# A graph layer's scatter: groups 128 to 143 of layer 2 taken by sheets instead of gathers

## The diff under test

Sheet 4 grows from 4 segments of two groups to 8, with windows of 8 columns for 7, and a sheet 5 of 4 segments with 56 columns is new. Layer 2 so takes 144 groups by sheets and gathers 247. Its one-hot products, 32 tiles before and 96 now, are spread over 60 groups, not 20. Four blocks of 512 nodes, not three, wait for the last sheet. The edges' rows are prepared for two blocks of 128 groups, since 144 is over 128, and the columns `src_col`, `rel_col` and `ew_col` are cut from 512 groups' to 392 groups' width.

```diff
+    TW = NG + NG % 2
...
-              (48, [(4, 2, 7)])]
+              (48, [(8, 2, 8)]),
+              (56, [(4, 2, 8)])]
...
-    MADE = [[3, 2, 1, 0], [4]]
-    USED = [[3, 2, 1, 0], [3, 2, 1, 0, 4]]
+    MADE = [[3, 2, 1, 0], [4, 5]]
+    USED = [[3, 2, 1, 0], [3, 2, 1, 0, 4, 5]]
...
+    FB = -(-FG // P)
+    FR = [min(P, FG - b * P) for b in range(FB)]
...
-    FRONT_C = [3, 3]
+    FRONT_C = [3, 4]
...
-    HOT_Q = [194, 20]
+    HOT_Q = [194, 60]
...
-        src_col = sb(edges, "src_col", [P, GT * GW], i32)
-        rel_col = sb(edges, "rel_col", [P, GT * GW])
-        ew_col = sb(edges, "ew_col", [P, GT * GW])
+        src_col = sb(edges, "src_col", [P, GT * TW], i32)
+        rel_col = sb(edges, "rel_col", [P, GT * TW])
+        ew_col = sb(edges, "ew_col", [P, GT * TW])
...
-                         for lo in range(0, GB, per) for what in ("src", "ew", "dst")] + [("front", [0, 1])]
+                         for lo in range(0, GB, per) for what in ("src", "ew", "dst")] + [("front", [b]) for b in range(FB)]
...
-                                g.tensor_scalar(past_row, rel_row, win, None, ALU.is_ge).then_inc(idx, 1)
-                                g.scalar_tensor_tensor(key_row, high_row, win, rel_row, ALU.mult, ALU.add).then_inc(idx, 1)
+                                for b in range(FB):
+                                    ins = g.tensor_scalar(past_row[:, b, :], rel_row[:, b, :], win[:, b:b + 1], None, ALU.is_ge)
+                                ins.then_inc(idx, 1)
+                                for b in range(FB):
+                                    ins = g.scalar_tensor_tensor(key_row[:, b, :], high_row[:, b, :], win[:, b:b + 1], rel_row[:, b, :],
+                                                                 ALU.mult, ALU.add)
+                                ins.then_inc(idx, 1)
```

More of the change, by code:

```diff
@@ L64, in build @@
     AW = N + P
-    assert FG <= min(P, NG) and FGL[0] % 4 == 0 and FG % 4 == 0 and NB % 2 == 0 and NB // 2 * W_WIN <= CH
+    assert FB < GB and FGL[0] <= P and FGL[0] % 4 == 0 and FG % 4 == 0 and NB % 2 == 0 and NB // 2 * W_WIN <= CH
     LN_EPS, BN_EPS, FFN_EPS = 1e-5, 1e-5, 1e-3
@@ L216, in first_layer @@
                 src_f, dst_f = in_agg(3), in_agg(4)
-                col_row, rel_row, past_row, key_row, high_row, low_row = (agg[0:FG, 1, i * GE:(i + 1) * GE] for i in range(6))
-                high_i = agg[0:FG, 1, 6 * GE:7 * GE].bitcast(i32)
-                least_row, most_row, base_r, under_row, over_row = (agg[0:1, 1, i * GE:i * GE + GW] for i in range(7, 12))
+                col_row, rel_row, past_row, key_row, high_row, low_row = (
+                    agg[:, 1, i * FB * GE:(i + 1) * FB * GE].rearrange("p (b e) -> p b e", e=GE) for i in range(6))
+                high_i = agg[:, 1, 6 * FB * GE:7 * FB * GE].bitcast(i32).rearrange("p (b e) -> p b e", e=GE)
+                least_row, most_row, base_r, under_row, over_row = (
+                    agg[0:1, 1, 7 * FB * GE + i * GW:7 * FB * GE + (i + 1) * GW] for i in range(5))
+                assert 7 * FB * GE + 5 * GW <= AW
                 least = sb(s, "least", [1, 8])
-                past_c = sb(s, "past_c", [P, 1])
+                past_c = sb(s, "past_c", [P, FB])
                 w1 = sb(s, "w1", [P, KC, C])
@@ L225, in first_layer @@
                 seg_min = sb(s, "seg_min", [1, len(SEGS)])
[L226 to L230, removed]
+                seg_row = sb(s, "seg_row", [1, FB * P])
+                last_row, win_row = sb(s, "last_row", [1, FB * P]), sb(s, "win_row", [1, FB * P])
+                seg_c, shift_c = sb(s, "seg_c", [P, 3 * FB]), sb(s, "shift_c", [P, FB])
+                tile_min, window_f = sb(s, "tile_min", [P, FB * GT]), sb(s, "window_f", [P, FB * GT])
+                window_i = sb(s, "window_i", [P, FB * GT], i32)
                 group_min = sb(s, "group_min", [P, GB])
@@ L329, in _ @@
                                allow_small_or_imprecise_dtypes=True)
-                        if FG < P:
-                            g.memset(last_row[:, FG:P], 0.0)
-                            g.memset(win_row[:, FG:P], 0.0)
+                        if FG < FB * P:
+                            g.memset(last_row[:, FG:FB * P], 0.0)
+                            g.memset(win_row[:, FG:FB * P], 0.0)
                         for (m, n, w, win), k in zip(RUNS, RUN_S):
@@ L419, in _ @@
                                 g.wait_ge(idx, WINDOW_I)
-                                g.dma_start(window_dram, window_i[0:FG, :]).then_inc(window_st, 16)
+                                for b, r in enumerate(FR):
+                                    g.dma_start(window_dram[b * P:b * P + r, :], window_i[0:r, b * GT:(b + 1) * GT]).then_inc(window_st, 16)
                             if i == I_SEG:
@@ L429, in _ @@
                                 g.wait_ge(side_p, TURNS + i - I_TURN + 1)
-                                for n, gb in enumerate(bs):
[L431 to L436, removed]
+                                if what == "front":
+                                    b, r = bs[0], FR[bs[0]]
+                                    for n, x in enumerate((key_col, low_col)):
+                                        ins = g.activation(
+                                            x[:, :].rearrange("p (j f) -> p j f", f=FG)[:, :, b * P:b * P + r],
+                                            pT[(i - 1) % 2][:, n * GE:(n + 1) * GE].rearrange("p (j f) -> p j f", f=P)[:, :, 0:r],
+                                            ACT.Copy)
+                                    bs = []
+                                for n, gb in enumerate(bs):
                                     ins = g.activation(
-                                        dstbuf[:, :].rearrange("p (j q) -> p j q", q=GW)[:, :, gb * P:(gb + 1) * P],
-                                        pT[(i - 1) % 2][:, n * GE:(n + 1) * GE].rearrange("p (j q) -> p j q", q=P), ACT.Copy)
+                                        dstbuf[:, :].rearrange("p (j q) -> p j q", q=TW)[:, :, gb * P:min((gb + 1) * P, TW)],
+                                        pT[(i - 1) % 2][:, n * GE:(n + 1) * GE].rearrange("p (j q) -> p j q", q=P)[
+                                            :, :, 0:min(P, TW - gb * P)], ACT.Copy)
                                 ins.then_inc(turn_a, 1)
@@ L501, in _ @@
                                 g.tensor_reduce(group_max[:, :], dst_f[:, :, :], AX.X, ALU.max)
-                                g.tensor_reduce(tile_min[:, :], dst_f[:, 0, :].rearrange("p (j e) -> p j e", e=P), AX.X,
+                                g.tensor_reduce(tile_min[:, :], dst_f[:, 0:FB, :].rearrange("p b (j e) -> p (b j) e", e=P), AX.X,
                                                 ALU.min).then_inc(idx, 1)
-                                g.tensor_single_scalar(high_i, raw["src"][0:FG, 0, :], P.bit_length() - 1,
+                                g.tensor_single_scalar(high_i, raw["src"][:, 0:FB, :], P.bit_length() - 1,
                                                        ALU.arith_shift_right).then_inc(idx, 1)
@@ L508, in _ @@
                                 g.wait_ge(idx, HIGH)
-                                g.scalar_tensor_tensor(low_row, high_row, float(P), src_f[0:FG, 0, :], ALU.mult,
+                                g.scalar_tensor_tensor(low_row, high_row, float(P), src_f[:, 0:FB, :], ALU.mult,
                                                        ALU.subtract).then_inc(idx, 1)
@@ L521, in _ @@
                                                     flat[0:1, SEG_G[k]:SEG_G[k + m]].rearrange("o (m n) -> o m n", n=n), AX.X, ALU.min)
+                                if FG < FB * P:
+                                    g.tensor_copy(seg_row[:, FG:FB * P], flat[0:1, FG:FB * P])
                                 g.tensor_copy(base_f[:, :], flat[0:GB, 0:P]).then_inc(idx, 1)
@@ L526, in _ @@
                                                   seg_min[:, k:k + m].unsqueeze(2).broadcast_to([1, m, n]))
-                                if FG < P:
-                                    g.tensor_copy(seg_row[:, FG:P], base_f[0:1, FG:P])
                                 g.tensor_copy(base_i[:, :], base_f[:, :])
@@ L532, in _ @@
                                 flat = pT[(i - 1) % 2]
-                                low, last, win = (seg_c[0:FG, n:n + 1] for n in range(3))
-                                by_tile = [v.rearrange("p (j e) -> p j e", e=P) for v in (rel_row, col_row)]
+                                low, last, win = (seg_c[:, n * FB:(n + 1) * FB] for n in range(3))
+                                by_tile = [v.rearrange("p b (j e) -> p (b j) e", e=P) for v in (rel_row, col_row)]
                                 g.wait_ge(side_p, SEG_COLS)
-                                g.tensor_copy(seg_c[:, :], flat[:, 0:3]).then_inc(idx, 1)
+                                g.tensor_copy(seg_c[:, :], flat[:, 0:3 * FB]).then_inc(idx, 1)
@@ L537, in _ @@
                                 g.wait_ge(idx, SEGC)
```

(63 more changed lines are left out.)

## The computation

```python
def _hconv(x, src, dst, ew, w1, b1, w2, b2, g, b):
    h = jax.nn.relu(x @ w1 + b1)
    msg = ew[:, None] * h[src]
    agg = jax.ops.segment_sum(msg, dst, num_segments=x.shape[0])
    h = agg @ w2 + b2
    return jax.nn.relu(_bn(h, g, b))
```

## Where the time went without the edit

| what | before |
|---|---|
| time, median of 3 (lowest to highest) | 4946.27 us (4942.85 to 4946.55) |
| the profiled execution's own time | 4946.81 us |
| its span | 4945.0 us |
| PE busy | 4509.3 us (91%) |
| POOL busy | 2225.6 us (45%) |
| DVE busy | 2551.7 us (52%) |
| ACT busy | 2204.0 us (45%) |
| layer 2's gathers | about 1,780 to 3,125 us of the span |

### Its profile

One profiled execution on the slowest core, in us unless ns is written; L12 is line 12 of the kernel. 1 busy time (PEld: TensorE's weight loads), 2 busy tenths in 40 slices (PEclk: granted clock), 3 DMA queues, 4 the chain that ended last, 5 costly groups with the idle time before them and its releaser, 6 DMA issues. The chain is left out here.

```text
span 4945.0 us, 69886 instructions
## 1 busy us (share of the span) xinstructions
PE 4509.3 (91%) x25525; PEld 3743.7 (76%) x25525; DVE 2551.7 (52%) x5624; ACT 2204.0 (45%) x3514; POOL 2225.6 (45%) x2341
## 2 busy tenths in 40 slices
PE   7778999999999589898989988399999999999999
PEld 6676777888666576677866677388888888888888
DVE  7666677766233652121122222566566656665665
ACT  5644455544111551000000000477777777777776
POOL 1577777766777467777777777600000000000000
PEclk9889999999999799999999998699999999999999
DMA  5568886889665267677766676311101110111110
GB/s 163 175 209 270 286 292 216 263 261 298 237 217 177 73 237 268 217 232 240 254 231 227 222 232 192 114 31 35 26 27 35 35 26 27 35 35 26 27 30 15
DMA packets 591461, 767.86 MB, mean 155 GB/s; under 512 B 150928, under 2 KB 484219, under 8 KB 584718
## 3 DMA queue, kind: packets, MB, share of 16 engines
q1 hardware_dynamic: 328176, 378.73, 22.7%
q0 software_dynamic: 104016, 282.36, 18.1%
q10 hardware_dynamic: 158926, 102.28, 7.0%
HBM read 610.69 MB, written 139.88 MB: 152 GB/s over the span
## 5 line engine op out<-in xcount | busy, mean ns | idle before, releaser
L1067 PE MATMUL pf<-work 128*128 128x484 f32 (+4 forms) x3528 | 1191.8, 474 | 50.0 <-DMA work<-front 50.0
L1015 POOL DMA_INDIRECT wst<-h,src_col x1072 | 1059.5, 988 | 354.7 <-issue 307.2
L1067 PEld LDWEIGHTS pf<-work 128*128 128x128 f32 x3528 | 637.1, 193 | 337.3 <-issue 228.8
L2059 DVE TENSOR_TENSOR f_hl<-f_hf,f_hh 128x1024 fp32r<-128x1024 f32 (+1 forms) x400 | 479.6, 1199 | 636.6 <-ACT f_hf L1922 636.2
L1915 ACT ACTIVATE f_hh<-f_p,f_sh,f_sc 128x512 fp32r<-128x512 f32 (+1 forms) x800 | 571.0, 767 | 398.0 <-PE f_p L2157 396.0
L1213 ACT ACTIVATE ah<-agg 128x1024 fp32r<-128x1024 f32 (+1 forms) x50 | 51.8, 1037 | 1483.4 <-DVE agg L1379 1482.8
L1099 PEld LDWEIGHTS ps<-oh,wst 128*128 128x128 f32 x4288 | 545.9, 199 | 155.6 <-DMA wst<-h,src_col 80.9
L1099 PE MATMUL ps<-oh,wst 128*128 128x128 f32 x4288 | 567.4, 285 | 90.9 <-DMA wst<-h,src_col 80.1
L1015 POOL DMA_INDIRECT f_xr<-h,src_col x534 | 525.8, 985 | 180.4 <-issue 150.6
L1015 POOL DMA_INDIRECT f_u<-h,src_col x528 | 519.5, 984 | 179.3 <-issue 153.4
L1922 ACT ACTIVATE f_hf<-f_p,f_sh,f_sc 128x512 f32<-128x512 f32 (+1 forms) x800 | 571.4, 773 | 0.0
(11 more groups left out here) (281 smaller groups left out, 7555.2 us busy)
## 6 DMA issues: line engine op xcount, KB each, us to landing
work<-h SPq DMA_DIRECT2D x216, 512.0 KB
work<-front SPq DMA_DIRECT2D x50, 1024.0 KB
work<-front SPq DMA_DIRECT2D x50, 968.0 KB
front<-agg ACTq DMA_DIRECT2D x24, 1600.0 KB, 12.8
work<-front SPq DMA_DIRECT2D x50, 576.0 KB
work<-front SPq DMA_DIRECT2D x50, 512.0 KB
front<-agg ACTq DMA_DIRECT2D x11, 2200.0 KB, 10.6
wst<-h,src_col POOLq DMA_INDIRECT x1072, 3.7
```

The lines of the kernel that those rows point to most:

```text
L1015: g.indirect_dma_start(G[t % R], None, h_dram[layer], bass.IndirectOffsetOnAxis(ap=src_col[:, col:col + 1], axis=0)).then_inc(ga[t % R], 16)
L1067: ins = g.matmul(pF[:, k, 0:count * w].rearrange("p (s c) -> p s c", c=w), HB[a % 2][0:r, n, k * P:(k + 1) * P], x, start=b == 0, stop=b = ...
L2059: g.tensor_tensor(hlo[l][q % 2][:, :, 0:nn], hf[l][:, :, 0:nn], hhi[l][q % 2][:, :, 0:nn].bitcast(fp32), ALU.subtract).then_inc(f_lo[l], 1)
```

## On the chip

Change in run time: +1.6%.

The changed kernel takes 5027.61 us (median of 8 runs, 5014.36 to 5030.98) against 4944.56 us (8 runs, 4939.79 to 4947.61). The ratio is 1.0165, with a 95% interval of 1.0154 to 1.0176: some 82 us. The profiled execution took 5018.49 us, 9 us under its median, with a span of 5016.5 us; so the two traces show 71.5 us of the 82.

What follows compares the result with a forecast made beforehand. Layer 2's scatter was taken to turn from GpSimd's gathers to TensorE's matmuls as its bound. 1,270 - 1,240 + 15 - 25 - 15 + 12 was put at about +20 to +30 us: 4,972 us expected, range 4,930 to 5,015.

Steps and rivals of the forecast that it cites:

- the turn to matmul-bound: Layer 2's scatter: TensorE needs 1,270 us for groups that GpSimd could feed in 1,160 us, so matmuls set the pace.
- TensorE's 1,120 us become 1,270: Layer 2's groups before the last 20: TensorE's work of 1,120 us grows by a net 150 us.
- the steadier clock: Layer 2's scatter: TensorE's clock at 1.00 for 0.97 gives back about 25 us.
- the sheets' added products: Layer 2's sheets: 384 and 224 columns in place of 192 add some 145 us of TensorE.
- the one-hot products: Layer 2: 64 tiles' products through one-hots, four matmuls of 392 columns, add 45 to 60 us of TensorE.
- the gathered products of layer 2: Layer 2: the 64 gathered tiles' own products, 4 records each, go, which saves 35 us of TensorE.
- 15 us for imperfect filling: Layer 2's sheet stretch: 15 us added to TensorE's 1,270 us because it is not filled perfectly.
- Its 1,240 us for the stretch before: Layer 2 before the change: 243 groups at about 5.1 us of GpSimd's gathers each take 1,240 us.
- The 16 gathers that now run ahead: Layer 2's tail after the last sheet products: gathers already running ahead shorten it by about 15 us.
- 12 us for the preparation and the late block: Doubled preparation and a fourth late block of nodes together cost about 12 us.
- The rival, that busy time compresses when tiles lie ready and the saved gathers show: Layer 2: TensorE's time, stretched by gather waits, compresses; kernel near 4,920 us; chance 0.22 for faster by over 0.2%.

## Review

### Why the forecast had the side right and the size wrong

**The main cause of the 82 us.** The larger step pushes layer 2 from the gathers' pace over to TensorE's. Before, GpSimd issued a group of four gathers each 5.2 us and TensorE had 4.7 us of work for it, its share of the sheets' products (h times the stored matrices of edge counts) included. After, TensorE has 5.6 us of work and is the limit: it takes 5.8 us a group (1,314 us for 225), and GpSimd waits 177 us for it. The run that shows it took half of the step, without the 56-column sheet: TensorE's work was 5.0 us a group, the pace stayed at 5.20 us, GpSimd waited 14 us for it, and the kernel took 4911.3 us, 32 us less than before the change. The other half alone turns this into 5027.6 us: it saves 32 gathers and adds 79 us of TensorE's busy time (1,171 to 1,250 us), 25 more batches of loads and the waits for them (10 us of TensorE's waits for transfers become 39).

| stretch with layer 2's sheets | groups | us | us a group | TensorE busy, us a group |
|---|---|---|---|---|
| before | 243 | 1265 | 5.21 | 4.7 |
| half of the step | 235 | 1222 | 5.20 | 5.0 |
| the change | 225 | 1314 | 5.84 | 5.6 |

**Right: the turn to matmul-bound, and TensorE's work.** The forecast said that the stage turns from gather-bound to matmul-bound, and that TensorE's 1,120 us become 1,270, or 1,245 at the steadier clock. Measured: 1,140 and 1,250 us, with the granted clock at 0.97 before and 0.99 after. Its parts were off in opposite ways: the sheets' added products took 139 us by busy time where 145 were counted, the one-hot products 69 where it was 45 to 60, and the gathered products of layer 2 fell by 73 us (577 to 504) where 35 were counted.

**Wrong by most: 15 us for imperfect filling.** The forecast allowed TensorE, once it was the limit, 15 us without work. It is idle 56 of the 1,306 us. The largest entry in its waits there is for the sheets' transfers:

```profile
PE pf L1098 <- DMA work<-front: 38.6, 41, 2.5
PE ps L1130 <- DVE oh L1290: 5.4, 2, 3.2
PE px L1130 <- DVE oh L1290: 4.9, 2, 2.8
PE px L1084 <- DVE agg L1328: 4.5, 3, 2.3
```

Before the change it waited mostly for gathers, 90 us in three of these rows:

```profile
PE ps L1099 <- DMA wst<-h,src_col: 46.1, 34, 3.2
PE px L1099 <- DMA f_u<-h,src_col: 26.7, 20, 3.1
PE pf L1067 <- DMA work<-front: 23.7, 22, 3.7
PE px L1099 <- DMA f_xr<-h,src_col: 16.9, 15, 2.9
```

The forecast had no term for loads. Each pass over a sheet reads all of h again, 512 KB a batch, whatever the sheet's width; a sheet of 224 columns gives little work to hide that behind: 15.3 us of waits come before its products, 1.4 us before those of the sheet of 384. The new sheet is not where the waits grew, though: the sheet of 192 columns that stood last before had 14.8 us. They grew at the sheets of 288 and 256 columns, from 0.5 and 7.8 to 10.6 and 11.3 us, which are packed behind 27 and 24 groups now and were behind 38 and 34. The 23.7 us of such waits before fell in a stretch that the gathers paced; now TensorE sets the pace, and they add to it. With the late sheets' loads of h cut to an eighth (their products then use what the buffer held) the kernel took 4998.6 us, 27 us less than the changed kernel. For this stretch the forecast comes to 1,260 us (1,270 + 15 - 25), and 1,314 were measured: 41 of the 54 us are the idle time. Its 1,240 us for the stretch before were 25 us short too, as a group took 5.2 us and not 5.1, and this hid half of the error. So the stretch grew by 49 us, where the forecast's terms give 20.

**Wrong sign: the tail.** "The 16 gathers that now run ahead shorten the tail by about 15 us." The tail grew by 9. After the last sheet product 20 groups (79 tiles) were left before, and 22 (87 tiles) after, since the cost table's steps ended the sheets two groups early. Most of the lead was there before the change too. Of the 79 tiles 69 were still to be gathered when the tail began, and 72 of the 87 after it, so the lead grew from 10 tiles to 15 and not by 16, and the 8 more tiles outweigh it. The fourth late block of nodes can't be seen in the tail. With 20 groups left it took 103 us before and 107.5 with the preparation alone changed, with three late blocks both times, and 106.5 us with half of the step and four.

**About right: 12 us for the preparation and the late block.** The preparation for two blocks, put alone into the kernel before, cost 7 us (4946.4 us), and the start of layer 1 moved by 8. The trace has layer 2 start 15 us later; the other 7 arise in layer 1, whose schedule is the same and whose time went from 1,597 to 1,607 us over all the traces. Much of them is spread, and a small real part isn't excluded.

**The sum.** The forecast's terms, 20 - 15 + 12, rounded up to 20 to 30 us, stand against 49 + 9 + 15 = 73 us between the traces. The other 10 us of the 82 are the distance of the profiled executions from the medians. The range ended 13 us short of the measured time.

**The rival, that busy time compresses when tiles lie ready and the saved gathers show, fell for the whole step.** Part of it is real: a record of a gathered product (a float32 matmul leaves two) took 0.139 us before (265.9/1920) and 0.130 after (257.7/1984). For the half step the saved gathers do show.

**Columns alone are not the whole loss.** With the two late sheets multiplied over 208 of 608 columns, and all else the same (the other columns' sums are left out), the kernel took 4991.3 us, 35 us less only: the first four sheets were still packed behind 162 groups. Spread again over 195 groups they let groups go at 5.19 us each for 1,000 us, but the two narrow sheets, now behind 25 groups, then waited 91 us for transfers, and the kernel took 5024.4 us. With those transfers cut from 56 to 14 MB it took 4925.4 us, 14 us under the kernel before. That removes nearly all of the added columns (400 of 416) and somewhat more than the added bytes (42 MB for 34), and leaves the 64 added one-hot tiles; of the 80 us of GpSimd that 64 gathers take (1.25 us each) only 14 show. Columns and transfers together thus make up the loss; how the 82 us divide between the two stays open, since each hides behind the other.

### What to carry to other kernels

When work moves from one engine to another in a paced pipeline, compare the two engines' work for each item: moving pays until the receiver's work reaches the giver's pace, and past it the added work shows in the time. Here the crossing lies between 5.0 and 5.6 us of work a group, at a pace of 5.2. Try the half step: here it gained 32 us, where the whole step lost 82. Count in the pass's own loads of h, which don't shrink with its width, and the closer packing of the other passes. Remember that in TensorE's order everything behind a late transfer waits too.

### What the runs showed of the hardware that was not expected

Waits for loads came with a lower clock. Where the two narrow sheets stood behind 25 groups (2,800 to 3,100 us) TensorE was busy 206 of 300 us and its granted clock was 0.81, where it was 0.99 in the 1,000 us before. After one wait of 4.7 us a gathered group's 16 records took 3.7 us, at a granted clock of 0.50 (the level of 1.2 GHz), and the next groups' 16 took 2.0 us at 1.00 (2.4 GHz). So GpSimd's 8.6 us of waiting there hold more than the load's delay. Cutting a batch's loads to a quarter of their bytes about halved the longest wait only, from 5.4 to 2.4 us.
